# Block attention: own start places for the tiles of the opening phase, and new places for the items of the steady phases

## The edit

The tiles of a phase that doesn't score start at FIRST in place of START, and most places of items in a phase are other ones. No instruction is added or removed.

```diff
--- before.py
+++ after.py
@@ -1315,43 +1315,44 @@
             STEPS = N1 * NPR
             GRAIN = 3
             START = [0, 30, 63, 96]
+            FIRST = [4, 33, 63, 98]
             LAG = 10
-            PROJ = [0, 1, 3, 4]
+            PROJ = [0, 1, 2, 4]
             MEANS = 13
             GATES = 21
-            ROWS = [25, 32, 39, 43]
-            VAL = [59, 62, 63, 67]
+            ROWS = [26, 31, 39, 43]
+            VAL = [58, 62, 66, 67]
             TURN = 84
             TMAX = 7
-            ADD = [1, 9, 16, 20]
-            FIN = 128
-            TH = [124, 134]
-            KV = 7
-            KK = [27, 33]
-            KQ = [39, 44]
-            TAKE = 69
-            PLACE = 34
-            KM = 7
-            OGT = 128
-            KH = [124, 137]
+            ADD = [2, 10, 15, 19]
+            FIN = 127
+            TH = [126, 135]
+            KV = 9
+            KK = [26, 32]
+            KQ = [40, 45]
+            TAKE = 70
+            PLACE = 32
+            KM = 6
+            OGT = 130
+            KH = [123, 137]
             ROT = 5
-            SPLIT = [9, 12]
+            SPLIT = [9, 11]
             KMEAN = 17
-            GR = [21, 24, 25]
-            CHO = [26, 27, 31, 32, 34, 35]
-            NORM = [85, 87]
-            XADD = [9, 11, 18, 21]
+            GR = [23, 24, 25]
+            CHO = [26, 27, 29, 30, 31, 34]
+            NORM = [85, 88]
+            XADD = [9, 10, 17, 19]
             MS = [55, 56]
-            OG = [97, 104, 112, 114]
-            LNS = [22, 26, 27, 47]
-            LNH = [84, 91, 93, 99]
-            SMAX = [17, 19]
-            PROT = 8
-            PCOPY = 10
-            PSQ = 42
-            PROOT = [58, 59, 80, 91]
-            GATE = [114, 126, 128, 137]
-            PLN = 52
+            OG = [93, 101, 102, 115]
+            LNS = [26, 27, 31, 43]
+            LNH = [81, 89, 91, 92]
+            SMAX = [16, 18]
+            PROT = 5
+            PCOPY = 6
+            PSQ = 37
+            PROOT = [53, 66, 83, 100]
+            GATE = [104, 106, 119, 128]
+            PLN = 41
 
 
             def carry_wait():
@@ -1359,7 +1360,8 @@
                 nc.vector.memset(tick[:, :], 0.0)
 
             def due(w, k, after):
-                return START.index(k - after) if w.make and k - after in START else None
+                starts = START if w.score else FIRST
+                return starts.index(k - after) if w.make and k - after in starts else None
 
             def due_group(w, k, after):
                 cycle = 2 * N1 * GRAIN
```

## What the kernel has to compute

```python
q = (hidden_states @ Wq.T).reshape(B, S, H, D)
k = (hidden_states @ Wk.T).reshape(B, S, H, D)
v = (hidden_states @ Wv.T).reshape(B, S, H, D)
q, k = (_rope(q), _rope(k))
kmean = k.reshape(B, NC, C, H, D).mean(axis=2)
gate = jnp.einsum('bshd,bnhd->bhsn', q, kmean)
gate = jnp.where(future[None, None], NEG, gate)
gate = jnp.where(self_blk[None, None], -NEG, gate)
_, topk_idx = jax.lax.top_k(gate, TOPK)
...
scores = jnp.einsum('bshd,bthd->bhst', q, k) * scale
scores = jnp.where(allowed, scores, NEG)
p = jax.nn.softmax(scores, axis=-1)
o = jnp.einsum('bhst,bthd->bshd', p, v)
g = (hidden_states @ Wg1.T @ Wg2.T).reshape(B, S, H, D)
rms = jax.lax.rsqrt(jnp.mean(o * o, axis=-1, keepdims=True) + EPS)
o = o * rms * o_norm_weight * jax.nn.sigmoid(g)
return o.reshape(B, S, H * D) @ Wo.T
```

## Baseline

| what | value |
|---|---|
| median of 3 runs | 1117.63 us (1116.64 to 1121.26) |
| profiled execution, own time | 1123.29 us |
| its span | 1121.5 us |
| mean granted TensorE clock | 0.885 |
| PE busy | 887.8 us (79%) |
| DVE busy | 754.0 us (67%) |
| ACT busy | 628.2 us (56%) |
| POOL busy | 489.8 us (44%) |

### Its profile

The page is one execution under the profiler, slowest core; times in us unless marked ns, Lnnn a source line. Parts: engine busy times, 40 slices in busy tenths (PEclk is TensorE's granted clock), DMA queues, the critical chain, the costliest instruction groups (busy, mean ns, idle before and its releaser), DMA issues. The chain is left out here.

```text
span 1121.5 us, 22717 instructions
## 1 busy us (share of the span) xinstructions
PE 887.8 (79%) x6873; PEld 616.6 (55%) x6936; DVE 754.0 (67%) x3678; ACT 628.2 (56%) x1204; POOL 489.8 (44%) x608
## 2 busy tenths in 40 slices
PE   3478896689923668999999989999999982999960
PEld 2355665469812445566556646566565541768850
DVE  2989977353343358979798877979888753363342
ACT  2345543248811337877777866777777760216850
POOL 1344533632453433347283644727355415064243
PEclk9689988979965669999999999999999995598985
DMA  7900000256841000000000000000000002329854
GB/s 251 294 24 1 2 1 1 76 177 223 263 130 54 0 1 1 1 2 1 1 3 2 2 4 2 2 2 2 2 1 1 2 1 61 109 83 306 267 166 136
DMA packets 70656, 74.64 MB, mean 67 GB/s; under 512 B 6905, under 2 KB 66434, under 8 KB 70530
## 3 DMA queue, kind: packets, MB, share of 16 engines
q1 hardware_dynamic: 64386, 56.33, 15.6%
q0 software_dynamic: 6144, 16.79, 4.7%
HBM read 38.23 MB, written 34.87 MB: 65 GB/s over the span
## 5 line engine op out<-in xcount | busy, mean ns | idle before, releaser
L1831 DVE TENSOR_REDUCE b_negmax<-b_bank 128x1 f32<-128x384 f32 (+3 forms) x384 | 225.2, 592 | 66.7 <-PE b_bank L1503 64.4
L1696 ACT ACTIVATE b_PT<-b_bank 128x512 f32<-128x512 f32 x320 | 188.8, 606 | 55.1 <-PE b_bank L1536 51.4
L1532 PE MATMUL b_bank<-b_QT,b_KT 128*128 128x128 bf16 (+2 forms) x508 | 121.2, 300 | 5.3 <-ACT b_PT L1696 4.7
L1501 PE MATMUL b_bank<-b_KT,b_QT 128*128 128x128 bf16 (+3 forms) x453 | 111.7, 294 | 6.4 <-issue 2.9
L513 DVE COPY f_w_now<-f_w 128x512 f32 x124 | 54.4, 439 | 86.8 <-PE f_bank L361 43.8
L1955 POOL TENSOR_TENSOR b_rot<-b_rotA,b_rotB 128x256 f32<-128x256 f32 x32 | 23.2, 725 | 198.9 <-DVE b_rotB L1753 198.7
L1486 PE MATMUL b_bank<-b_identb,b_rows 128*128 128x128 bf16 x1024 | 83.9, 228 | 20.6 <-POOL b_rows L1971 8.2
L1503 PE MATMUL b_bank<-b_identb,b_tri 128*128 128x128 bf16 (+1 forms) x384 | 91.5, 238 | 8.4 <-issue 2.7
L1993 POOL TENSOR_TENSOR b_rms<-b_ms,minus_half 128x16 f32<-128x16 f32 x32 | 92.2, 2902 | 8.8 <-DVE b_ms L1899 8.8
L1553 PE MATMUL b_bank<-b_PT,b_VA 128*32 128x512 f32 (+3 forms) x1024 | 95.1, 444 | 0.2
L553 POOL DMA_INDIRECT sorted_x<-f_h,f_index x64 | 64.0, 999 | 70.5 <-DVE f_index L490 51.9
(11 more groups left out here) (270 smaller groups left out, 2140.9 us busy)
## 6 DMA issues: line engine op xcount, KB each, us to landing
f_xs<-sorted_x SPq DMA_DIRECT2D x28, 512.0 KB, 7.3
sorted_y<-f_xs SPq DMA_DIRECT2D x28, 512.0 KB, 7.6
sorted_x<-zeros SPq DMA_DIRECT2D x14, 512.0 KB, 6.1
f_w<-in_L_ffn_Wrt_up_dram SPq DMA_DIRECT2D x32, 128.0 KB, 2.9
f_w<-in_L_ffn_Wrt_down_dram SPq DMA_DIRECT2D x32, 128.0 KB, 3.0
x<-ttn_a_hidden_states_dram SPq DMA_DIRECT2D x4, 512.0 KB, 5.3
out_dram<-x SPq DMA_DIRECT2D x4, 512.0 KB, 4.6
f_xs<-sorted_x SPq DMA_DIRECT2D x4, 384.0 KB, 9.2
```

The source lines that it names most:

```text
L1501: pe.matmul(o[:, k, :], QT[:, 2 * p + a, i * P:wd], KT[:, 2 * p + a, 0:wd], start=(k == 0), stop=True, skip_group_check=True)
L1532: pe.matmul(o, K[:, 2 * q + a, j * P:(j + 1) * P], Q[:, 2 * q + a, j * P:T], start=(len(at) == 1), stop=True, skip_group_check=True)
L1696: act.activation(PT[:, r0:r0 + len(heads), c0:c0 + wd], bank[:, sbank[(N2 * p + n) % 2], 0:wd * len(heads)].rearrange("p (h w) -> p h w", ...
L1831: dve.tensor_reduce(negmax[:, p % 2, i, heads[0]:heads[0] + len(heads)], bank[:, rbank[n % 2], 0:wd * len(heads)].rearrange("p (h w) -> p ...
```

## Measured

Faster: a run takes 0.73% less time than it did.

| | before | after |
|---|---|---|
| median | 1118.78 us (1115.55 to 1122.05, 8 runs) | 1109.86 us (1108.53 to 1113.21, 8 runs) |
| ratio after to before | | 0.9927, 95% interval [0.9908, 0.9946] |
| span of the profiled execution | 1121.5 us | 1111.0 us |
| PE busy / DVE busy, whole span | 887.8 / 754.0 us | 883.1 / 748.4 us |

The account below looks back on a forecast made before the run. The prediction took TensorE as the bound of the scoring phases. It took 2.4 us there and 1.7 us in the opening, about 4 us, off 1117.6 and forecast 1114.0 us, range 1107.5 to 1119.5.

Parts of the forecast that it names:

- TensorE sets the pace in the scoring phases: Scoring phases: TensorE is busy 58.83 and 58.28 of 61 us, so new order could recover some 20 us at most.
- The new places win 0.3 us in each of eight phases, 2.4 us: Eight scoring phases: moved items win about 0.3 us of TensorE's 2.2 to 2.7 us idle in each, 2.4 us.
- What really moves: Steady phases: third projection piece before a first-pass score, one value-product group later, VectorE's selection pieces spread anew; 2.4 us.
- Most moved places change nothing, and ScalarE's order is nearly unchanged: Steady phases: items moved inside a gap between two score steps keep their neighbours, ScalarE's order nearly stays; no gain claimed.
- Three projection pieces in one gap could starve the maxima: Scoring phases: three 0.82 us pieces delay VectorE's maxima, 0.3 us for each of 28 tiles, 1124 us; slower had chance 0.11.
- The opening phase, 1.1 + 0.6 = 1.7 us: Opening phase: third tile's projection ends about 1.1 us sooner, its means start about 0.6 us sooner by ScalarE's copy order.
- the scoring term: Eight scoring phases: the 2.4 us that the forecast took off for the new order, an estimate of 0.3 us each.

## Looking back

### Why the prediction was right in its direction and range, and where it was wrong

**The main cause.** The change gave 8.2 us (ratio 0.9927 [0.9908, 0.9946]). In the profiled executions 6.6 us lie in the eight scoring phases (496.24 to 489.65 us from the first to the last row maximum) and 1.5 us in the opening phase (53.06 to 51.54 us). The scoring gain comes mostly from the new order of VectorE's items. Outside the edge of the loop, which is the last pair of heads of one turn and the first of the next, it is 5.4 us. There VectorE's items changed alone gave 3.6 us (time of the kernel: ratio 0.9978 [0.9961, 0.9994]); TensorE's items alone gave 2.15 us (0.9989 [0.9971, 1.0007]), half of which may be chance (one pair of heads took 7.50 or 8.04 us from phase to phase in one and the same order, as told below); both together gave 4.8 us. That with both changed all steady phases last as with the whole change, within 0.11 us, leaves nothing for ScalarE's and GpSimd's moves there.

**TensorE sets the pace in the scoring phases: half right.** The prediction read 58.83 and 58.28 us busy in stretches of 61 us and took TensorE as the bound everywhere. As a ceiling that held: TensorE's idle time in the eight phases was 24.8 us before and 18.5 after, and its busy time stayed the same (471.5 and 471.2 us). But within a phase the two engines take turns. Over the eight pairs of heads of one steady phase before, VectorE's idle time was 1.7, 3.8, 0.1, 0.2, 0.5, 0.7, 0.0 and 2.1 us. In the third, fourth and seventh pair it had next to no slack, and in the second and eighth much. TensorE idled most in the seventh and eighth (0.8 and 0.6 us), and 0.1 to 0.3 us in the others. The share of busy time over 61 us (54 us for VectorE) hid that. VectorE's maxima have 36.5 us of idle time before them in 320 us, 35.3 of them ended by scores, which the prediction took as room; but those waits lie in other pairs than the full ones.

**The new places win 0.3 us in each of eight phases, 2.4 us: the step that failed, by its size.** The prediction had no row for it; it was a share of the idle time. Measured were 6.6 us in all, 0.8 us a phase, and 5.4 outside the loop's edge. What it lacked was the balance between pairs. One steady phase (the sixth), pair by pair, 64.82 us before and 63.58 after:

```
pair of heads              1     2     3     4     5     6     7     8
before, us              8.20  9.29  5.70  9.98  6.94  8.63  8.04  8.04
after, us               8.17  9.21  5.74  9.31  7.20  8.84  7.88  7.24
```

The gain lies in the fourth, seventh and eighth pair, and part of it is given back in the fifth and sixth. In the seventh VectorE was busy for 8.03 of 8.04 us. That the balance makes the gain is read from these lengths; no run moved the items of the full pairs by themselves.

**What really moves: on VectorE the prediction named only the selection of chunks, and that step failed too.** By the diff its other items cross a score step as well: both products with the root, the first of the two gate multiplications, two of the four residual sums, the second split piece and all of the layer norm. With the gates and the choice moved alone, scoring was 1.3 us longer than before (497.50 against 496.24 us, one trace): the full seventh pair grew by 0.58 us (to 8.62 in this phase), and the eighth shrank by 0.4 to 0.7. With all of VectorE's items moved, one gate multiplication leaves the seventh pair, which then takes 7.88 us. So the gain comes from the items that the prediction left out, or from these together with the choice; which of them it takes was not tried.

The second part that it lacked: how long VectorE's instructions take hangs on what GpSimd does beside them. The same 1994 instructions took 422.2 us before and 416.7 after. That counts where VectorE has no slack. With only the opening's start places changed, the seventh pair of two phases took 7.50 us in place of 8.04, with the same instructions in the same order, mostly because a gate multiplication took 0.42 us beside GpSimd's subtraction and not 0.93. Elsewhere it need not count: with the choice of chunks moved alone VectorE was busy for 1.9 us less in all, and scoring was longer.

**Most moved places change nothing, and ScalarE's order is nearly unchanged: the second half holds.** By the lists each of ScalarE's moved items stays between the same two exponentials in a steady phase, and the kernel with VectorE's and TensorE's places alone was within 0.6 us of the full change outside the edge of the loop. The first half holds for ScalarE, and not for VectorE.

**Three projection pieces in one gap could starve the maxima, 0.3 us for each of 28 tiles, up to 1124 us: it doesn't happen.** With the third piece moved and nothing else, the steady phases took 64.42, 64.83 and 64.00 us, against 64.34, 64.82 and 64.00. What TensorE's order gains comes from its other moves that cross a score (one group of value products, two pieces of the output projection, the last transposes), and it wasn't tried which.

**The opening phase, 1.1 + 0.6 = 1.7 us: the sum is near (1.52), the path to it is not.** Both rearrangements show in the trace. Two pieces fill the gap of 1.12 us, and the sigmoid copy goes ahead of the query copy, after which the means wait for the rotation and no longer for ScalarE. Yet the third tile's means began 2.84 us sooner, not 1.7, and only 1.5 us of that reached the first score. Two things stand between. First, the own starts of the opening alone gave 0.16 us: VectorE then rotated the third tile ahead of the last step of the second tile's choice, and TensorE waited 1.25 us for that step. The third tile's means began 2.2 us sooner even so, but the fourth tile's only 0.2 us. In the kernel after, the choice ends one slot earlier and this wait is gone; VectorE's and TensorE's new places without the own starts gave nothing either (53.00 us). It takes both. Second, the clock: with the third projection piece moved alone, the opening took 51.78 us, while TensorE's stretch at 1.2 GHz there became 3.4 us long in place of 10.2 and the projection of the third tile took 3.06 us, not 3.73. In the kernel after, that stretch is short too (21.7 to 25.1 us after the first projection, 18.2 to 28.4 before), but the next one came earlier (28.6 to 38.8, not 31.8 to 38.7), and with it part of the lead went. So the order and the clock both act here; how the 1.5 us divide between them stays open, and that the sum came so near is in part luck.

**The range and the chances.** 1107.5 to 1119.5 us held the time, 1109.86 us, and 1114.0 was 4 us too high, which is the scoring term. (2.4 and 1.7 off 1117.6 make 1113.5; the forecast rounded up.) The measured change, 0.73%, is more than twice the forecast one (0.32%) and lies in the class "faster by over 0.5%", which had a chance of 0.31; the likeliest class, within 0.5%, had 0.58.

### What to carry to other kernels

Where two engines are both near 90% busy, cut the phase at a mark that recurs (here the first maximum of each pair of heads) and read each engine's idle time piece by piece: the pieces in which an engine has none are the first places to look at, and the average over the phase doesn't tell. Items on an engine that fills some pieces are to be judged as a set; some of them moved alone can cost time (1.3 us here) though the whole set wins. When such runs are compared by their traces, look at the same piece in all phases first: here one piece took 8.04 or 7.50 us with the same instructions, and a stretch after the loop's turn differed by the granted clock. A difference of a microsecond isn't put down to an edit before these are taken out.

### What the runs showed of the hardware

**VectorE's instructions wait, running, for GpSimd's.** The low part of the maxima is a subtraction of 128x8 elements that takes 0.16 to 0.18 us by itself. Timeline of the kernel before:

```profile
629.24 1.04 POOL L1988 TENSOR_TENSOR b_sq<-b_O 128x512 f32<-128x512 f32 x1
629.28 1.03 DVE L1846 TENSOR_TENSOR b_mrow<-b_negmax,b_mrow 128x8 bf16<-128x8 f32 x1
```

It started 0.04 us behind GpSimd's squares and lasted until they were done, six times as long as by itself. The Trainium skill, "SBUF — State Buffer", section "SBUF: two separate sides", says that VectorE and GpSimd share a pair of ports as an exclusive lock, which whichever starts first holds for its whole instruction, when VectorE has two inputs in SBUF (against a GpSimd instruction that reads SBUF) or runs in a two-port mode. By that rule the length of the GpSimd instruction and not VectorE's own size sets the loss, and the trace agrees: 1.03 us beside a GpSimd instruction of 1.04.

The gate multiplication (128x256 elements) took 0.41 us free of such overlap, 0.93 when it started beside GpSimd's subtraction of 0.67 us, and 1.04 when it started 0.38 us into a copy of 1.14 us. Which engine waits can turn on hundredths of a microsecond: with only the opening's start places changed, the same multiplication again started 0.02 us behind the same subtraction, and took 0.42 us while the subtraction took 0.96. Before and after, in the seventh pair of heads of a steady phase:

```profile
789.44 0.93 DVE L1910 TENSOR_TENSOR b_O<-b_O,b_gate 128x256 f32<-128x256 f32 x1
...
791.09 0.70 DVE L1910 TENSOR_TENSOR b_O<-b_O,b_gate 128x256 f32<-128x256 f32 x1
```

```profile
782.32 1.04 DVE L1912 TENSOR_TENSOR b_O<-b_O,b_gate 128x256 f32<-128x256 f32 x1
```

Its partner of that phase moved out of the pair. Not every overlap costs: beside GpSimd's powers (2.9 us each), which have SBUF inputs too, the product with the root took 0.41 to 0.42 us in all seven cases before. By the rule above it would have waited for the power's end; the traces don't show that. In all scoring phases the subtractions of 128x8 fell from 20.4 to 17.6 us and the products with the root from 7.1 to 5.8 us, while the gate multiplications rose from 9.0 to 9.6. What such a collision costs the phase is shown in one place, 0.54 us in the seventh pair (8.04 against 7.50 us); how much of the 6.6 us it makes up in all was not measured by itself.

**An idle of 2.9 us can cost 4.7.** At the edge of the loop, where its body starts again, TensorE stood idle for 2.92 us before and 2.3 us after, for no wait that the profile names. In seven of eight traces 3.4 us at 1.2 GHz followed, and the pair of heads behind the edge took 1.1 to 1.8 us more than the same pair in the first turn (9.71 against 7.93 before, 1.78 us on top of the 2.92). With the starts of the opening alone the clock stayed at 2.4 GHz and that pair took 7.79 us, against 7.93. The idle there was 2.58 us, longer than the 2.3 us after which the clock did fall, so its length alone doesn't decide.
